# Packing the tokens into 41 tiles and writing out the order at the end of the images

### What is the reference?

```python
h = tok(x, W_main, ...)                       # patches, shifted patches, layer norm
h = concatenate([h, txt], axis=1)             # (16, 324, 128)
h = h + attn(layernorm(h), Wq, Wk, Wv, gn_weight, gn_bias)
xf = layernorm(h).reshape(-1, 128)            # 5184 tokens
idx = top_k(xf @ gate_w.T, 1)                 # one of 8 experts; softmax of one weight is 1
y = w2[idx] @ (silu(w1[idx] @ xf) * (w3[idx] @ xf))     # inner width 512
y = y + gelu(xf @ sw1.T) @ sw2.T              # the shared layer, inner width 512
out = h + y
```

### What was edited?

- Behind the second norm the tokens are packed without regard to images: 40 tiles of 128 and one of 64, 41 instead of 48. SyncE copies each normed image into the packed tiles in pieces; the transposed rows are written by ScalarE straight into one long array, where SyncE had moved them from a small buffer. The gate logits are taken by packed tile, two or three per image.
- SyncE writes each image's residual to DRAM and reads it back in packed groups of four tiles.
- The shared layer works on 11 groups of 512 tokens (the last of 64) with 512-column hidden matmuls; one VectorE addition takes a whole group.
- The routing chooses the expert for the tiles of the first images ahead of the last logits; two short matmuls (the sums of earlier tiles, and the ranks) replace a part of VectorE's chain.
- The pipeline loop stops after 17 of 23 steps. What is left stands in one written-out list for each of PE, ACT, DVE and POOL; in those of PE, ACT and DVE the first groups of the shared layer stand between the pieces of images 13 to 15.

```diff
+PACKED = (ALL_TOKENS + P - 1) // P
+GROUP = 4
+GROUPS = (PACKED + GROUP - 1) // GROUP
...
+        STEPS = 17
+        SOME = packed_until(13)
...
             def move(i):
+                sp.wait_ge(s["mixed_s"], TILES * (i + 1))
+                at = i * TOKENS
+                sp.dma_start(base_rows[at:at + 2 * HALF].rearrange("(t n) c -> n t c", t=2),
+                             rows[0:HALF, i * TILES:i * TILES + 2, :]).then_inc(s["resid_saved"], 16)
+                sp.dma_start(base_rows[at + 2 * HALF:at + TOKENS],
+                             rows[:, i * TILES + 2, :]).then_inc(s["resid_saved"], 16)
                 sp.wait_ge(s["normed_s"], i + 1)
+                for t, a, k, p, n in pieces(i):
+                    sp.dma_start(packed[p:p + n, k, 0:P], normed[a:a + n, i % 2, t, :]).then_inc(norm_moved[i % 2], 16)
...
-            for i in range(IMAGES):
-                for t in range(TILES):
-                    j = TILES * i + t
-                    nc.gpsimd.indirect_dma_start(
...
+            for k in range(PACKED):
+                w = packed_rows(k)
+                nc.gpsimd.indirect_dma_start(
+                    out=sorted_rows,
+                    out_offset=bass.IndirectOffsetOnAxis(
+                        ap=slot_of[0:w, k:k + 1].bitcast(U32), axis=0),
+                    in_=packed[0:w, k, :], in_offset=None).then_inc(s["rows_sent"], 16)
...
-            run_images(step)
+            run_images(step, 0, STEPS)
...
+            def hidden(c, q):
...
+                nc.tensor.matmul(hidden_ps(c, q)[:, 0:n], sw1_sb[:, q * P:(q + 1) * P],
+                                 normed_t_all[:, c * GROUP * P:c * GROUP * P + n],
+                                 start=True, stop=True).then_inc(s["hid_done"], 1)
+
+            def shared(c, t):
...
+                for q in range(IC):
+                    mm = nc.tensor.matmul(shared_ps[c % 2][0:w, at:at + P], gelu_sb[c % 2][:, q, at:at + w],
+                                          sw2_sb[:, q, :], start=(q == 0), stop=(q == IC - 1))
...
+                nc.tensor.matmul(count_ps, const("ones"), earlier[:, 0:TABLE + 1:PACKED],
+                                 start=True, stop=True).then_inc(s["count_done"], 1)
...
+                nc.tensor.matmul(rank_ps, const("ones"), earlier[:, 0:TABLE], start=True, stop=False)
+                nc.tensor.matmul(rank_ps, const("before"), onehot[:, :, :].rearrange("p e t -> p (e t)"),
+                                 start=False, stop=True).then_inc(s["rank_done"], 1)
...
+            qkv(15, 1)
+            turn_back(13, 2)
+            hidden(0, 0)
+            turn_normed(12)
+            qkv(15, 2)
+            turn_k(14)
+            states(14)
+            gates(12)
+            scores(14, 0)
+            mix_input(14, 0)
+            hidden(0, 1)
+            scores(14, 1)
+            mix(14, 0)
+            hidden(0, 2)
...
+            hidden(0, 3)
+            mix_input(14, 2)
+            turn_q(15)
+            mix(14, 2)
+            turn_back(14, 1)
+            shared(0, 0)
...
+            turn_normed(14)
+            hidden(2, 0)
+            hidden(2, 1)
+            gates(14)
+            shared(1, 0)
+            turn_normed(15)
+            hidden(2, 2)
+            gates(15)
+            shared(1, 1)
+            shared(1, 2)
+            hidden(2, 3)
+            shared(1, 3)
+            count()
+            hidden(3, 0)
+            rank()
+            shared(2, 0)
...
+            take_logits(14)
+            choose(0, SOME)
+            take_logits(15)
+            choose(SOME, PACKED)
+            count_earlier()
+            region_starts()
+            slots()
+            add_base(1)
+            tile_experts()
```

More of the change, by code:

```diff
@@ L38 @@
 ROW_ID = P
-ROW = SENT + P
 LOADS = 8
@@ L64, with packed_rows, packed_until, pieces @@
 PAR_COLS = _at
+def packed_rows(k):
+    return min(P, ALL_TOKENS - k * P)
+def packed_until(i):
+    return (PACKED if i == IMAGES - 1 else (i + 1) * TOKENS // P) if i >= 0 else 0
+def pieces(i):
+    for t in range(TILES):
+        a = 0
+        while a < WIDTH[t]:
+            g = i * TOKENS + START[t] + a
+            n = min(WIDTH[t] - a, P - g % P)
+            yield t, a, g // P, g % P, n
+            a += n
+def moved_until(i):
+    return 16 * sum(len(list(pieces(j))) for j in range(i % 2, i + 1, 2))
+def group_tokens(c):
+    return min(GROUP * P, ALL_TOKENS - c * GROUP * P)
+def group_tiles(c):
+    return (group_tokens(c) + P - 1) // P
+def images_of_group(c):
+    return (c * GROUP * P + group_tokens(c) - 1) // TOKENS + 1
 def build(nc, x, txt, patch_w, params, w_qkv, w13, w2, sw1, sw2, consts, out):
@@ L162, in build @@
         gated = x_flat[:, 2 * INNER:4 * INNER].rearrange("p (b n) -> p b n", b=2)
[L164 to L177, removed]
+        gelu_sb = [x_flat[:, 0:IC * GROUP * P].rearrange("p (c n) -> p c n", c=IC),
+                   work[:, 0:IC * GROUP * P].rearrange("p (c n) -> p c n", c=IC)]
+        TABLE = PACKED * EXPERTS
+        logits = sb("logits", [P, PACKED, EXPERTS])
+        onehot = sb("onehot", [P, EXPERTS, PACKED])
+        earlier = sb("earlier", [P, TABLE + 1])
+        rt_m = sb("rt_m", [P, PACKED])
+        rt_best = sb("rt_best", [P, PACKED])
         rt_n = sb("rt_n", [P, EXPERTS])
@@ L257, in to_images, with run_images @@
             return min(max(n, 0), IMAGES)
-        def run_images(step):
+        def run_images(step, first=0, last=IMAGES + LAST):
             def at(n, lag, count=IMAGES):
                 return 0 <= n - lag < count
-            for n in range(IMAGES + LAST):
+            for n in range(first, last):
                 step(n, lambda lag, count=IMAGES: at(n, lag, count))
         NEWTON = 11
+        STEPS = 17
+        SOME = packed_until(13)
         block = ctx.enter_context(nc.Block())
@@ L311, in _ @@
                     load_x(i + 6)
+                for c in range(GROUPS):
+                    if images_of_group(c) == i:
+                        load_resid(c)
                 move(i)
+            for c in range(GROUPS):
+                if images_of_group(c) == IMAGES:
+                    load_resid(c)
             def load_w13(m, off, free):
@@ L718, in _ @@
             act.wait_ge(s["v_init"], 1)
[L719 to L734, removed]
+            run_images(step, 0, STEPS)
+            def gelu(c, q):
+                n = group_tokens(c)
+                act.wait_ge(s["hid_done"], IC * c + q + 1)
+                if q == 0 and c > 1:
+                    act.wait_ge(s["shared_done"], c - 1)
+                elif q == 0 and c > 0:
+                    act.wait_ge(s["mix_done"], TILES * IMAGES)
+                nc.scalar.activation(gelu_sb[c % 2][:, q, 0:n], hidden_ps(c, q)[:, 0:n],
+                                     ACT.Gelu).then_inc(s["gelu_done"], 1)
@@ new lines, in _ @@
+            xin_copy(15)
+            mix_copy(13, 0)
+            v_copy(14, 2)
+            norm_out(12)
+            mix_copy(13, 1)
+            v_copy(15, 0)
+            mix_copy(13, 2)
+            v_copy(15, 1)
+            normed_copy(12)
+            q_plain(14)
+            q_heads(14, 1)
+            q_heads(14, 0)
+            k_copy(14)
+            v_copy(15, 2)
+            gelu(0, 0)
+            mix_copy(14, 0)
+            key_square(15)
+            gelu(0, 1)
+            gelu(0, 2)
@@ new lines, in _ @@
+            mix_copy(14, 1)
+            gelu(0, 3)
+            norm_out(13)
+            mix_copy(14, 2)
+            q_heads(15, 0)
+            q_plain(15)
+            normed_copy(13)
+            q_heads(15, 1)
+            k_copy(15)
+            mix_copy(15, 0)
+            mix_copy(15, 1)
+            norm_out(14)
+            mix_copy(15, 2)
+            gelu(1, 0)
+            gelu(1, 1)
+            gelu(1, 2)
+            normed_copy(14)
+            gelu(1, 3)
+            norm_out(15)
@@ L738, in row_t_copy @@
+            gelu(2, 0)
+            normed_copy(15)
+            gelu(2, 1)
+            gelu(2, 2)
+            gelu(2, 3)
+            gelu(3, 0)
+            gelu(3, 1)
+            gelu(3, 2)
+            gelu(3, 3)
+            gelu(4, 0)
+            gelu(4, 1)
+            gelu(4, 2)
+            gelu(4, 3)
+            for c in range(5, GROUPS):
+                for q in range(IC):
+                    gelu(c, q)
             def row_t_copy(j, b, again):
@@ L926, in gates @@
                     pe.wait_ge(s["logits_done"], i)
-                for t in range(TILES):
-                    mm = nc.tensor.matmul(gate_ps[:, t * EXPERTS:(t + 1) * EXPERTS],
-                                          normed_t[:, t, :], par("gate"), start=True, stop=True)
+                first = packed_until(i - 1)
+                for k in range(first, packed_until(i)):
+                    w = packed_rows(k)
+                    at = (k - first) * EXPERTS
+                    mm = nc.tensor.matmul(gate_ps[0:w, at:at + EXPERTS], normed_t_all[:, k * P:k * P + w],
```

(189 more changed lines are left out.)

276 lines of the change are left out of this document (120 added, 156 removed).

### What did one profiled run look like?

One profiled execution on the slowest core, in us unless ns is written; L12 is line 12 of the kernel. 1 busy time (PEld: TensorE's weight loads), 2 busy tenths in 40 slices (PEclk: granted clock), 3 DMA queues, 4 the chain that ended last, 5 costly groups with the idle time before them and its releaser, 6 DMA issues.

```text
span 506.7 us, 12766 instructions
## 1 busy us (share of the span) xinstructions
PE 451.5 (89%) x3876; PEld 375.0 (74%) x3877; DVE 281.2 (55%) x963; ACT 235.3 (46%) x580; POOL 294.0 (58%) x334
## 2 busy tenths in 40 slices
PE   3476999999999999989885989999999999999991
PEld 2454666777677777755663778888999999999991
DVE  0146999999999999996764351111233333333331
ACT  1356666777677767663433423343332323333230
POOL 4246565566566666563521057777267777776772
PEclk9578999999999999996777899999999999999997
DMA  8956112222221222110112045232468888777840
GB/s 297 296 155 236 33 34 77 72 68 77 79 57 51 72 71 79 31 31 14 30 30 59 0 134 171 85 85 71 135 187 269 282 269 264 252 262 235 265 134 0
DMA packets 47197, 63.97 MB, mean 126 GB/s; under 512 B 9860, under 2 KB 35654, under 8 KB 46896
## 3 DMA queue, kind: packets, MB, share of 16 engines
q1 hardware_dynamic: 42256, 53.68, 35.1%
q0 software_dynamic: 4608, 8.06, 4.9%
q10 hardware_dynamic: 288, 1.65, 0.8%
HBM read 46.77 MB, written 11.78 MB: 116 GB/s over the span
## 4 chain that ended last, share of the span: by engine, by line
PE 45%; DVE 13%; POOL 10%; ACT 8%; issue 7%; DMA 2%; SPq 1%; POOLq 0%; ACTq 0%; DVEq 0%
POOL sorted_rows L495 9%; PE quad L1083 8%; PE bank L1066 8%; PE bank L1073 4%; PE quad L1073 4%; PE quad L867 4%; ACT near_sb L661 4%; DVE work L1178 3%; PE bank L881 3%; PE bank L826 2%; PE bank L892 2%; DVE square L1143 2%; PE bank L928 2%; DVE rows L1188 2%; DVE rot_b L1165 2%
## 5 line engine op out<-in xcount | busy, mean ns | idle before, releaser
L495 POOL DMA_INDIRECT sorted_rows<-rows,slot_of x48 | 46.6, 970 | 38.8 <-DVE slot_of L1423 24.5
L519 POOL DMA_INDIRECT out<-work,token_buf x48 | 48.5, 1011 | 21.3 <-issue 16.9
L783 PE MATMUL bank<-x_sb,patch_w_sb 128*128 128x196 f32 x192 | 52.1, 377 | 9.1 <-DMA x_sb<-in_x 5.9
L510 POOL DMA_INDIRECT work<-base_rows,token_buf x48 | 48.7, 1016 | 18.6 <-issue 12.2
L1178 DVE TENSOR_TENSOR work<-quad,const_sb 98x784 f32<-98x784 f32 (+1 forms) x48 | 50.5, 1051 | 5.0 <-PE quad L867 2.6
L728 ACT ACTIVATE work<-quad 128x324 f32<-128x324 f32 x64 | 28.2, 441 | 52.3 <-PE quad L1001 48.2
L1083 PE MATMUL quad<-w_sb,x_sb 128*128 x384 | 50.9, 276 | 0.4 <-DVE x_sb L1447 0.3
L1066 PE MATMUL bank<-row_t,w_sb 128*128 128x128 f32 x384 | 50.8, 275 | 0.0
L783 PEld LDWEIGHTS bank<-x_sb,patch_w_sb 128*128 128x128 f32 x192 | 35.4, 214 | 19.3 <-issue 8.2
L1011 PEld LDWEIGHTS bank<-sw_sb,work 128*98 128x98 f32 (+1 forms) x384 | 44.2, 174 | 5.2 <-DVE rows L1438 2.6
L1083 PEld LDWEIGHTS quad<-w_sb,x_sb 128*128 128x128 f32 x384 | 46.7, 192 | 0.7 <-issue 0.7
(11 more groups left out here) (125 smaller groups left out, 954.0 us busy)
## 6 DMA issues: line engine op xcount, KB each, us to landing
w_sb<-in_w SPq DMA_DIRECT2D x48, 512.0 KB
x_sb<-in_x SPq DMA_DIRECT2D x15, 588.0 KB, 4.0
sorted_rows<-pad_row SPq DMA_DIRECT2D x1, 3168.0 KB, 17.5
token_buf<-sorted_rows SPq DMA_DIRECT2D x48, 66.0 KB
rows<-token_buf SPq DMA_DIRECT2D x16, 192.0 KB, 2.4
w_sb<-in_w SPq DMA_DIRECT2D x1, 2048.0 KB, 8.4
normed_t_all<-normed_t SPq DMA_DIRECT2D x16, 98.0 KB, 2.1
base_rows<-rows SPq DMA_DIRECT2D x16, 98.0 KB
```

Of the source, the lines that this page charges most:

```text
L495: nc.gpsimd.indirect_dma_start(out=sorted_rows, out_offset=bass.IndirectOffsetOnAxis(ap=slot_of[0:WIDTH[t], j:j + 1].bitcast(U32), axis=0) ...
L510: nc.gpsimd.indirect_dma_start(out=base_c[:, off % 4, :], out_offset=None, in_=base_rows, in_offset=bass.IndirectOffsetOnAxis(ap=id_of(off ...
L519: nc.gpsimd.indirect_dma_start(out=out_rows, out_offset=bass.IndirectOffsetOnAxis(ap=id_of(off), axis=0), in_=fin_c[:, off % 4, :], in_off ...
L783: mm = nc.tensor.matmul(patch_ps, patch_w_sb[:, k, :], x_sb[:, i % 2, k, :], start=(k == 0), stop=(k == KC - 1))
```

### How long did it take before?

| | us |
|---|---|
| median of 3 runs | 512.67 (506.74 to 514.36) |
| the profiled execution | 508.48 |
| its span | 506.7 |
| PE busy | 451.5 (89%) |
| POOL busy | 294.0 (58%) |
| DVE busy | 281.2 (55%) |
| ACT busy | 235.3 (46%) |

### Did it help?

Change in run time: -3.9%.

The changed kernel takes 487.81 us (median of 4 runs, 486.21 to 491.38), the kernel before in the same comparison 506.74 us (median of 3 runs, 505.19 to 512.67): ratio 0.9608, 95% interval 0.949 to 0.9727, faster by 3.9%. The time lies inside the predicted range, near its low end.

The account below looks back on a forecast made before the run. The expert start was taken to wait for TensorE's shared layer (334 us) and GpSimd's scatter (first transpose 341 us). GpSimd ending last gave 19 us gain, less 2 us for the drain: 495 us, between 486 and 504.

Parts of the forecast that it names:

- Two paths end together and the expert stage is not touched: Before the experts: TensorE's shared layer ends about 360.5 us, GpSimd's last scatter 357.84; the gain is the experts' earlier start.
- Routing takes 9 us in place of 20, 41 scatters take 51 us, GpSimd ends last: Scatter path behind the last gates: 11 us less routing, 9 us less scattering; rows sorted about 338 us, first expert transpose 341.
- The shared layer leaves 58 us behind the last gates and ends at 334 us: TensorE path: packed shared layer about 72 us, about 14 us of it placed ahead of the last gates.
- The mis-sized term: TensorE in the drain: inserted work partly holds up images 14 and 15; 2 us taken off the gain.
- TensorE is nearly full in the drain, by those 90%: TensorE in the drain: 90% busy at 0.67 of its clock, so inserted work is not free.
- The last gates end at 275.6 us, as before: Last image's gate logits: their end at 275.6 us was kept as the starting point of both paths.
- A denser stream wins back some clock: TensorE in the drain: the denser stream was taken to win back some clock, with only 2 us deducted.
- The way the time could have ended on the other side: Drain: clock stays at 0.67, 14 us become 21, all on the last images' chain; 514 us, no gain (within 2%: 0.14).
- The size: Whole kernel: 19 us gain less 2 us for the drain, 495 us; faster by over 2%: 0.82.

### Why was the prediction right, and where it was off?

The main cause: in the kernel before, two paths reached the expert stage together, TensorE's shared layer at 360.5 us and the rows sorted by GpSimd's scatter, landed at 357.8 us. The change shortened both, and the expert stage starts at 336.4 us. On TensorE the time came for the most part from 14 us of the shared layer placed between the pieces of the last images, where they delayed the last gates (the gate logits of the last image) by about 1 us. With these pieces put back behind the last gates, and all the rest of the change kept, the kernel took 505.49 us against 487.81 us, no different from the kernel before (ratio 0.9982, 0.9952 to 1.0012). On the scatter's side the time came from 41 scatters instead of 48 and from the shorter routing: seven more scatters cost 9.6 us, the old order of the routing 5.8 us, both together 12.7 us. Packing and routing in the plain loop, without the written-out lists, took 500.95 us. So with either path left long no more than 5 to 7 of the 19 us remain: the later of the two sets the start.

Point by point:

- **Two paths end together and the expert stage is not touched: right.** The start moved by 24.1 us, the span by 22.3. The stage itself lost 1.8 us, as TensorE waits 3.83 us for the rows and then starts at a lower clock (0.77 over 330 to 340 us); that was not forecast. In three other runs, of kernels with a part of this change and no such wait, the stage took 145.5 us; in all four with a wait it took 147.3 to 148.1.
- **Routing takes 9 us in place of 20, 41 scatters take 51 us, GpSimd ends last: right.** Routing took 8.4 us and the scatters 50.8 us from the start of the first to that of the last (281.34 to 332.11); the last landed 2.2 us after its start, and the first transpose came 2.1 us later, where 2.4 and 3 had been added. (The 1.25 us for one scatter is 59.9 us over 48; between 48 starts lie 47 steps of 1.27 us. For 41 that comes to the same 51 us.)
- **The shared layer leaves 58 us behind the last gates and ends at 334 us: right.** It was 59.6 us, to 332.6 us.
- **The mis-sized term: 2 us off, since TensorE shows 90% busy in the drain and inserted work partly holds up the images.** It was about 1 us. Six pieces, 5.5 us of matmuls, did not move the transposes of image 15's keys at all (260.27 us with them, 260.38 without, in two runs alike up to the first piece). From these keys to the end of the last gates it took 17.6 us before (258.03 to 275.6, clock 0.89) and 18.5 us after (254.47 to 273.0, clock 1.00) with ten more pieces in between, 8.7 us of matmuls.
- **TensorE is nearly full in the drain, by those 90%: read at the wrong place.** They stand over 230 to 240 us, ahead of nearly all of the inserted pieces, and there TensorE's clock did set the pace: from the transposes of image 13's keys to image 14's the same lists took 17.9 us at a clock of 0.71 and 13.5 us at 1.00 in different runs. Most pieces stand behind, where it did not: from image 14's keys to image 15's all eight kernels took 12.5 to 12.8 us, at clocks from 0.73 to 1.00. TensorE was busy for 11.32 us of that before, at a clock of 0.76, for 8.47 us at 1.00 in the lists without pieces, and for 12.08 us at 1.00 with them; busy time at a lower clock hid the room. The Trainium skill, "Perfetto Trace Analysis", section "Identifying the Most-Contended Engine", calls matmul busy time no good measure of how close TensorE is to its limit, and names the achieved share of the peak matmul rate and the weight loads' busy share instead. The trace agrees on matmul busy time, by these 11.32 and 8.47 us. As a measure of room the weight loads' busy time does no better here: it was 7.88 and 5.70 us in the same two stretches, and behind the last gates, where TensorE had no gap, 45.0 of 59.6 us.
- **The last gates end at 275.6 us, as before: 2.6 us off.** They ended at 273.0 us, and that is luck of the profiled execution. Most of the lead arose ahead of most pieces, between image 13's keys and image 14's: 15.1 us at a clock of 0.89 against 17.7 us at 0.61 in the kernel before. With the same lists and seven more scatters the last gates ended at 278.7 us, 3.1 us later than in the kernel before.
- **A denser stream wins back some clock: right, and with the waiting time it is why the insertion is nearly free.** Without the pieces, in the same lists, the way from image 15's keys to the last gates took 21.8 us at a clock of 0.52. With matmuls of the same shapes in their place, whose results nothing reads, it took 18.3 us at 1.00, and the first four hidden matmuls of the shared layer behind the gates 3.7 us instead of 5.1; the kernel took 496.74 us instead of 505.49. So of the 17.7 us that the pieces are worth in these lists about 5 us are the clock by these traces, 8.9 us (496.74 less 487.81) are the useful work that no longer stands behind the images, and 3.7 us lie ahead of image 15's keys: 2.9 of them between image 13's keys and image 14's, where the clock was lower (0.71 against 0.89) already ahead of the first inserted matmul. Why it was is not shown. Against the plain loop, 500.95 us, the lists with their pieces are worth 13.1 us. The Trainium skill, "TensorE: Matmul & The Clock Gate", section "Part 1: The HAM clock gate (the "warmup" mystery)", says that the throttled state is the default and that activity releases it; the trace agrees, by 0.52 and 1.00 in these two runs.
- **The way the time could have ended on the other side** (clock at 0.67, the inserted 14 us grown to 21 and all on the chain, 514 us) did not occur: in all five profiles with inserted matmuls the clock was 1.00 from 250 us to the last gates. In each of the three without them it was 0.66 or lower in two of the three stretches of 10 us from 250 to 280 us.
- **The size.** 495 us was forecast as 17.7 us off the 512.67 us of the first three runs. The kernel before took 506.74 us in the comparison, and 506.9 and 506.0 us beside the two sets of experiments, so the gain was 18 to 19 us, close to the 17 that the terms gave. That the time came out near the low end of the range is for the most part the starting figure, some 6 us too high. In the profiles the first transpose came 4.6 us before the forecast 341 us: 2.6 by the last gates, which is luck, 0.6 by the routing, the rest by the scatters, the landing and the loading of the rows.

Left open: why the lists without the pieces (505.5 us) are slower than the plain loop (501.0 us). From image 15's keys to the last gates the loop took 17.9 us at a clock of 0.88, these lists 21.8 us at 0.52; no run changed the clock without changing the work.

### What carries over to other kernels?

Before a stage with two suppliers, read both of them off the trace: work taken from one pays only as far as the other allows. A pipeline's drain, where each engine waits for the others, is a place for independent matmuls: here they took TensorE's waiting time and kept its clock up. How much room there is, read in the very stretch where the work is to go, and from the gaps at the full clock: at 0.76 TensorE looked busy for 11.3 of 12.8 us where at 1.00 it was 8.5 of 12.6.

### What was not expected of the hardware?

Useless matmuls made the kernel faster: 14 us of them between the pieces of the last images took the time from 505.49 to 496.74 us, about 5 us of it by the clock. And the same lists did not get the same clock in every execution. In four profiles whose TensorE lists are alike up to the last gates, the granted clock over 230 to 240 us was 1.00 in two, 0.83 and 0.68, and from the transposes of image 13's keys to the end of the last gates they took 44.5 us in both at 1.00, 46.1 and 48.9 us. As they also reached these keys up to 5 us apart, the last gates ended at 270.3 and 275.3, 273.0 and 278.7 us. In the last of these no inserted piece stands ahead of 245.5 us, so the pieces did not decide the clock there; what did was not tried.
